# Causal attention in a small language-model tower: exponential sums from the activation engine, inverse sums folded into the matrix that turns the weights, and scores taken two sequences ahead

## The chip, the cores and the metric

The kernel runs on one core of one Trainium2 chip. A core has five engines with a queue each, which talk by semaphores: TensorE (PE; its weight loads are listed apart as PEld), VectorE (DVE), ScalarE (ACT), GpSimd (POOL) and SyncE (SP), which here issues transfers. The metric is the device time of the whole program in microseconds (us). The kernel before was timed three times: median 3362.6 us, 3355.08 to 3363.53.

## The reference

64 sequences of 256 tokens with 64 channels pass an embedding, attention over rows, a block of causal attention and dense experts, a state-space block and sparse experts. Only the causal attention is touched by the change. Cut to what matters:

```
h = _rmsnorm(x, ln1_w)
q = (h @ wq.T)   # 4 heads of 16
k = (h @ wk.T)   # 2 heads, each used by two query heads
v = (h @ wv.T)
q = q * cos + _rotate_half(q) * sin
k = k * cos + _rotate_half(k) * sin
scores = einsum('bhtd,bhsd->bhts', q, k) / sqrt(16)
scores = where(causal, scores, -1e30)
att = softmax(scores, axis=-1)
y = einsum('bhts,bhsd->bhtd', att, v)
x = x + y @ wo.T
```

## The kernel before, in words

`causal_attention` (line 733 on) handles one sequence of 256 tokens in each step, and writes each engine's program separately in the function `step(b, r, at)` of that engine. In step b an engine does the late work on sequence b and the early work on sequences up to b+5, so that several sequences are in flight. `steps` (line 782) writes the first 6 steps one by one, the next 56 as a hardware loop of 14 rounds with 4 steps in each (`ROUND` = 4; the loop's branch is line 790), and the last 3 one by one. The order within each engine is fixed by that text; engines meet only at semaphores. `need` puts a wait on a semaphore and counts it in a second semaphore (`kit.hold`, line 99). In the loop, the number waited for is computed from the loop register.

What a step does, in the names of the code:

- SP loads the rows `H` of a sequence. DVE (lines 865, 867) subtracts the mean: `cen`. ACT (line 919) squares it with `accum_out`, which gives sums `st`; DVE (883, 884) makes `var`; POOL (815 to 820) raises it to the power -0.5 and makes `u`; PE (1009) turns `u` over, ACT (895) copies it out as `ht`, and PE (956 to 960, `project`) makes q, k and v in the PSUM tiles `ps_a`, `ps_b`. DVE (856 to 859) applies the rotary tables, POOL (825) adds the two halves of `k`.
- `scores` (PE, 936 to 943): the mask and q times k for the 4 heads into `ps_s`, which is 4 banks of PSUM and has one copy only. A query block of 128 tokens sees 128 keys, the second block sees 256. So the columns of a head are 128 and 256. `scores` of a sequence waits for `exps` of the one before it, as `ps_s` must have been read.
- DVE takes the maxima `mx` (844, 845) and their negative `nm` (847). ACT takes the exponentials into `E`: 4 of 128 columns (907), and 4 of 256 columns (912). Between these two groups ACT copies out a turned block (899, `turned(2, 2)`).
- `turn` (PE, 948) turns a block of `E` over, query by key to key by query, for 4 heads, with `pe.transpose` and an identity, into `ps_t`. There are three blocks g = 0, 1, 2. ACT copies blocks 0 and 2 into `ET` (899), DVE block 1 (851).
- `attend` (PE, 963 to 976): `v` times `ET`, and `ones` times `ET`, which gives the sums of the exponentials. DVE takes their reciprocal for 128 columns (875), and multiplies (877): `yt`. PE (1001) multiplies by the output weights, and DVE (872) adds the result to the rows `X2`.

On PE, a step is: scores of sequence b+1, turns 0 and 1 of sequence b, `project` of b+3, turn 2 of b, `attend` of b, the output product of b-1, and the turning of `u` of b+4. On ACT it is: `ht` of b+3, block 0 of b, the 128-column exponentials of b+1, block 2 of b, the 256-column exponentials of b+1, squares of b+5.

The stage behind it, `dense_experts`, is written without a loop.

Of the kernel before, what the change touches and what calls it, by code (L numbers as in the profile page):

```python
# [25 lines left out]
ALU = mybir.AluOpType  # L26
# [3 lines left out]
P = 128  # L30
# [10 lines left out]
class Kit:  # L41
# [11 lines left out]
    def sb(self, ctx, name, shape, dt=F32):  # L53
        return ctx.enter_context(self.nc.sbuf_tensor(name, shape, dt))
# [678 lines left out]
def causal_attention(nc, kit, wts, h1, H, X2):  # L733
# [6 lines left out]
    with ExitStack() as c:  # L740
# [3 lines left out]
        wa, wb, wo, ropeq, ropek = wts.qkv_a, wts.qkv_b, wts.causal_o, wts.ropeq, wts.ropek  # L744
        identb = sb("identb4", [P, P], BF16)
        mask = sb("mask", [P, P], BF16)
        ones = sb("ones4", [P, 48])
        cen = sb("cen4", [P, 2, 2, D])
        sq = sb("sq4", [P, 2, D])
        u = sb("u4", [P, 2, 2, D])  # L750
# [8 lines left out]
        v = sb("v4", [P, 4, 2, 4, 48])  # L759
        mx = sb("mx4", [P, 2, 4])  # L760
        nm = sb("nm4", [P, 2, 4])
        E = sb("E4", [P, 2, 4, 3 * P])
        ET = sb("ET4", [P, 3, 4, P])
        rsum = sb("rsum4", [P, P])
        yt = sb("yt4", [P, P])
        ps_s = kit.ps(c, "ps_s", [P, 4, 512])
        ps_t = kit.ps(c, "ps_t4", [P, 2, 4, P])
        ps_a = kit.ps(c, "ps_a4", [P, 512])
        ps_b = kit.ps(c, "ps_b4", [P, 512])
        names = ("rows_in cen_ready sq_ready var_ready u_ready ht_done ht_out proj q_out k_half k_out v_out scores nm_ready "  # L770
                 "exps t_done t_outa t_outd y_done yt_out o_done o_out mask_ready").split()
        s = {n: sem(n + "_4") for n in names}
        block = kit.block(c)
        SCALE = 16 ** -0.5
        AHEAD, BEHIND, ROUND = 5, 1, 4

        def need(eng, name, value):

            if not isinstance(value, int) or value > 0:
                kit.hold(eng, s[name], value)  # L780

        def steps(eng, step):

            def at(b, n):
                return not isinstance(b, int) or 0 <= b + n < SEQ
            first = 1
            loops = (SEQ - AHEAD - first) // ROUND
            for b in range(-AHEAD, first):
                step(b, b % ROUND, at)
            with eng.Fori(0, loops) as i:  # L790
                for r in range(ROUND):
                    step(i * ROUND + first + r, (first + r) % ROUND, at)
            for b in range(first + loops * ROUND, SEQ + BEHIND):
                step(b, b % ROUND, at)

        @block.sync
# [7 lines left out]
        @block.gpsimd  # L804
        def _(pool):
            pool.memset(half[:], -0.5)
            pool.drain()

            def step(b, r, at):
                if at(b, 4):  # L810

                    n = b + 4
                    need(pool, "var_ready", n + 1)
                    need(pool, "ht_done", n)
                    pool.tensor_tensor(rs[:], var[:], half[:], ALU.pow)  # L815
                    pool.drain()
                    mid = cen[:, (r + 4) % 2]
                    pool.tensor_tensor(X2[:, bass.ds(n * 2, 2), :], mid, bcast(rs[:, 0], D), ALU.mult)
                    pool.tensor_tensor(u[:, :, 0], mid, bcast(rs[:, 1], D), ALU.mult)
                    pool.tensor_tensor(u[:, :, 1], mid, bcast(rs[:, 1], D), ALU.mult).then_inc(s["u_ready"], 1)  # L820
                if at(b, 3):

                    n = b + 3
                    need(pool, "k_half", n + 1)
                    pool.tensor_tensor(k[:, (r + 3) % 2], kt[:, 0], kt[:, 1], ALU.add).then_inc(s["k_out"], 1)

            steps(pool, step)

        @block.vector
        def _(dve):  # L830
            dve.sem_inc(s["rows_in"], 16)
            dve.sem_inc(s["o_out"], 1)
            dve.memset(v[:], 0.0)
            dve.memset(ones[:], 0.0)
            dve.drain()
            dve.memset(ones[:, 16:32], 1.0)
            dve.tensor_copy(identb[:], ident[:])
            dve.tensor_copy(mask[:], maskf[:])
            dve.drain().then_inc(s["mask_ready"], 1)

            def step(b, r, at):
                if at(b, 1):
                    need(dve, "scores", b + 2)
                    dve.tensor_reduce(mx[:, 0], ps_s[:, :, 0:P], AX_X, ALU.max)
                    dve.tensor_reduce(mx[:, 1], ps_s[:, :, LEN:2 * LEN], AX_X, ALU.max)
                    dve.drain()
                    dve.tensor_scalar(nm[:], mx[:], -SCALE, None, ALU.mult).then_inc(s["nm_ready"], 1)
                if at(b, 0):
                    need(dve, "t_done", b * 3 + 2)
                    need(dve, "y_done", b)  # L850
                    dve.tensor_copy(ET[:, 1], ps_t[:, 1]).then_inc(s["t_outd"], 1)
# [20 lines left out]
                    dve.tensor_tensor(xx, xx, ps_b[:, 384:512].rearrange("p (t d) -> p t d", t=2), ALU.add).then_inc(s["o_out"], 1)  # L872
                if at(b, 0):
                    need(dve, "y_done", b + 1)
                    dve.reciprocal(rsum[:], ps_t[:, 1, 1])
                    dve.drain()
                    dve.tensor_tensor(yt[:], ps_t[:, 1, 0], rsum[:], ALU.mult).then_inc(s["yt_out"], 1)
                if at(b, 5):
                    n = b + 5
                    need(dve, "sq_ready", n + 1)  # L880
# [8 lines left out]
        def _(act):  # L889
            def step(b, r, at):  # L890
# [10 lines left out]
                if at(b, 0):  # L901
                    need(act, "y_done", b)
                    turned(0, 1)
                if at(b, 1):
                    need(act, "nm_ready", b + 2)
                    for h in range(4):
                        act.activation(E[:, (r + 1) % 2, h, 0:P], ps_s[:, h, 0:P], ACT.Exp, bias=nm[:, 0, h:h + 1], scale=SCALE)
                if at(b, 0):
                    turned(2, 2)
                if at(b, 1):  # L910
                    for h in range(4):
                        e = act.activation(E[:, (r + 1) % 2, h, P:3 * P], ps_s[:, h, LEN:2 * LEN], ACT.Exp, bias=nm[:, 1, h:h + 1], scale=SCALE)
                    e.then_inc(s["exps"], 1)
                if at(b, 5):
                    n = b + 5
# [9 lines left out]
        def _(pe):  # L925
# [19 lines left out]

            def turn(r, g):
                for h in range(4):
                    mm = pe.transpose(ps_t[:, g % 2, h, :], E[:, r % 2, h, P * g:P * g + P], ident[:])
                mm.then_inc(s["t_done"], 1)

            def project(n):
# [11 lines left out]
            def attend(n, r):  # L963
                for t, g, keys in ((0, 0, 0), (1, 1, 0), (1, 2, 1)):
                    if g == 0:
                        need(pe, "v_out", n + 1)
                        need(pe, "t_outd", n + 1)
                    if g == 2:
                        need(pe, "t_outa", n * 2 + 2)
                    at = slice(16 - 16 * t, 48 - 16 * t)  # L970
                    for what in range(2):
                        for h in range(4):
                            w = slice(32 * h, 32 * h + 32)
                            left = ones[:, at] if what else v[:, r % 4, keys, h, at]
                            mm = pe.matmul(ps_t[w, 1, what, :], left, ET[:, g, h, :], start=(g == 0 and what == 0), stop=(g == 2), tile_position=(0, 32 * h), **skip)
                mm.then_inc(s["y_done"], 1)

            def step(b, r, at):
                if at(b, 1):
                    scores(b + 1, r + 1)  # L980
                if at(b, 0):
                    need(pe, "exps", b + 1)
                    need(pe, "t_outa", b * 2)
                    turn(r, 0)
                    need(pe, "yt_out", b)
                    turn(r, 1)
# [1579 lines left out]
```

## Time and profile before

| | |
|---|---|
| median of 3 runs | 3362.6 us |
| profiled execution | 3359.64 us |
| its span | 3357.7 us |
| causal attention in the span | about 734 to 1234 us |
| PE busy over the span | 2329.8 us (69%) |
| DVE busy | 1936.5 us (58%) |
| ACT busy | 1179.4 us (35%) |
| POOL busy | 1438.2 us (43%) |

The profile follows one execution. A busy share is an average over stages with different limits, so for this change only the stage of causal attention is read. Matmul rows overlap each other, because PE starts one while the last still drains: how long a matmul occupies the engine is the distance between starts, not the length of a row. The same holds, less strongly, for ACT and DVE. The profiled execution took 1.9 us more than its span, and lies 3.0 us under the median.

### The profile page before, as it was taken

What the parts mean: (1) busy time and instruction counts of PE and PEld (TensorE: products, weight loads), DVE (VectorE), ACT (ScalarE), POOL (GpSimd) and SP (SyncE); (2) the same over time, 40 slices, a digit from 0 to 9 for tenths busy, and PEclk for the clock granted to TensorE, in tenths of its full rate; (3) what the DMA queues carried; (4) which work ended last, traced back from release to release, by engine and by line L of the source; (5) the groups of instructions that cost most, each with busy time, mean ns of one, the idle gap of its engine ahead of it and who ended that gap; (6) DMA issues with size and microseconds to landing.
All of it is one profiled execution on the core that took longest, in us unless ns stands there. A gap on an engine that the chain in (4) does not pass through costs nothing. (4 is left out here: it accounts for less than half of the span.)

```text
span 3357.7 us, 62925 instructions
## 1 busy us (share of the span) xinstructions
PE 2329.8 (69%) x17860; PEld 1480.9 (44%) x17868; DVE 1936.5 (58%) x4611; ACT 1179.4 (35%) x2349; POOL 1438.2 (43%) x1574
## 2 busy tenths in 40 slices
PE   2656658978888869999999954545333331799990
PEld 1434335756666653333333322212123220788880
DVE  2222233438888867777777658888878883011115
ACT  0222212216666643334344346666611110122220
POOL 6777772013333323333333210000007777577771
PEclk9778778989999989999999976766555555555555
DMA  3122122421000004344433512122200000445545
GB/s 70 50 62 59 53 62 86 125 80 30 13 0 0 0 11 96 85 85 85 85 85 85 192 50 88 66 110 75 90 26 25 26 25 26 109 127 129 132 109 150
DMA packets 231184, 240.11 MB, mean 72 GB/s; under 512 B 128411, under 2 KB 171705, under 8 KB 221823
## 3 DMA queue, kind: packets, MB, share of 16 engines
q1 hardware_dynamic: 156031, 180.51, 19.8%
q0 software_dynamic: 30720, 29.62, 3.6%
q10 hardware_dynamic: 44288, 28.32, 3.0%
q8 instruction: 57, 0.93, 0.1%
q14 instruction: 88, 0.72, 0.1%
HBM read 176.46 MB, written 64.03 MB: 72 GB/s over the span
## 5 line engine op out<-in xcount | busy, mean ns | idle before, releaser
L283 POOL DMA_INDIRECT gath<-in_emb,rows_now x384 | 395.1, 1029 | 128.6 <-issue 128.6
L2351 POOL DMA_INDIRECT ys_dram<-y,to x320 | 314.6, 983 | 129.0 <-issue 93.2
L1308 ACT ACTIVATE gate<-ps_g 128x512 f32<-128x512 f32 (+2 forms) x352 | 210.0, 597 | 352.8 <-PE ps_u L1370 277.3
L2021 POOL DMA_INDIRECT xs_dram<-rows,slot_now x256 | 263.5, 1029 | 113.8 <-issue 113.5
L1369 PE MATMUL ps_g<-flt,dense_up 64*128 64x512 f32 x512 | 268.8, 625 | 26.6 <-DVE hid L1244 26.6
L1370 PE MATMUL ps_u<-xw,dense_up 64*128 64x512 f32 x512 | 269.8, 628 | 0.0
L1151 POOL TENSOR_TENSOR hid<-up,wide_r 126x512 f32<-126x512 f32 (+1 forms) x96 | 125.4, 1309 | 250.7 <-DVE up L1244 244.8
L2334 DVE COPY y<-ps_y 128x256 f32<-128x256 f32 x80 | 34.0, 425 | 337.3 <-PE ps_y L2382 337.3
L1244 DVE TENSOR_TENSOR hid<-ps_u,gate 128x512 f32<-128x512 f32 x256 | 171.7, 687 | 98.1 <-ACT gate L1308 71.9
L376 DVE COPY qk<-ps_qk 128x512 f32<-128x512 f32 (+1 forms) x68 | 44.8, 660 | 242.7 <-PE ps_qk L451 242.7
L1567 POOL TENSOR_TENSOR rs<-var,half 128x16 f32<-128x16 f32 x8 | 25.0, 3129 | 360.0 <-DVE var L1722 360.0
L1385 PE MATMUL ps_d<-hid,dense_down 128*64 128x512 f32 x512 | 171.9, 617 | 0.0
L2373 PE MATMUL ps_h<-xt,w 65*128 65x128 f32 x640 | 150.5, 412 | 14.2 <-DMA w<-in_moe_w 11.5
L2382 PEld LDWEIGHTS ps_y<-w,h 128*128 128x128 f32 x640 | 148.7, 319 | 13.1
L2373 PEld LDWEIGHTS ps_h<-xt,w 65*128 65x128 f32 x640 | 136.4, 314 | 30.1 <-issue 28.5
L476 PE MATMUL ps_t<-ident,ys 128*128 128x128 f32 x64 | 17.1, 418 | 187.3 <-DVE ys L370 187.3
L2203 PE MATMUL ps_x<-ident,rows 128*64 128x128 f32 x128 | 30.2, 417 | 161.2 <-DVE rows L2090 161.2
L815 POOL TENSOR_TENSOR rs<-var,half 128x4 f32<-128x4 f32 x64 | 65.2, 1018 | 176.6 <-DVE var L884 175.7
L2382 PE MATMUL ps_y<-w,h 128*128 128x64 f32 x640 | 138.3, 394 | 0.0
L2366 PE MATMUL ps_x<-ident,x 128*64 128x128 f32 x320 | 82.5, 412 | 71.8 <-DMA x<-xs_dram 71.8
L1369 PEld LDWEIGHTS ps_g<-flt,dense_up 64*128 64x128 f32 x512 | 80.7, 185 | 116.1 <-issue 113.9
L459 PEld LDWEIGHTS ps_att<-qk 64*64 64x64 f32 x2048 | 112.6, 135 | 42.5 <-issue 42.5
(379 smaller groups left out, 6344.6 us busy)
## 6 DMA issues: line engine op xcount, KB each, us to landing
wide_x<-wexp SPq DMA_DIRECT2D x64, 512.0 KB, 7.4
wide_r<-wexp SPq DMA_DIRECT2D x256, 84.0 KB
row_values<-v_now SPq DMA_DIRECT2D x16, 1024.0 KB, 4.0
v<-row_values SPq DMA_DIRECT2D x16, 1024.0 KB, 4.8
Bb<-bc_dram SPq DMA_DIRECT2D x16, 1024.0 KB, 4.7
Cb<-bc_dram SPq DMA_DIRECT2D x16, 1024.0 KB, 5.5
w<-in_moe_w ACTq DMA_DIRECT2D x160, 96.0 KB
w<-in_moe_w SPq DMA_DIRECT2D x160, 96.0 KB
```

Source lines behind the costliest of these rows:

```text
L283: pool.indirect_dma_start(gath[:, b, n, t, :], None, a[f"emb{n + 2}"], bass.IndirectOffsetOnAxis(ap=rows_now[:, b, n, t:t + 1], axis=0), b ...
L459: mm = pe.matmul(ps_att[r, p, :], qk[r, p % 2, 0, 64 * s:64 * s + 64], qk[r, p % 2, 1, 64 * s:64 * s + 64], start=False, stop=False, skip_ ...
L1151: pool.tensor_tensor(hid[r, j], up[r, j], wide_r[r, b, j], ALU.mult).then_inc(s["hid_p"], 1)
L1244: dve.tensor_tensor(up[r, j] if j < MIXED else hid[r, j % SL], ps_u[r, j % 3], gate[r, j % 4], ALU.mult).then_inc(s["upped"], 1)
L1308: act.activation(gate[r, j % 4], ps_g[r, j % 3], ACT.Silu).then_inc(s["gated"], 1)
L1369: pe.matmul(g, w13[one, e, :], flt[one, b], start=True, stop=True)
L1370: mm = pe.matmul(u, w13[other, e, :], xw[other, k], start=True, stop=True)
L1385: mm = pe.matmul(ps_d[q], w, hid[r, j % SL], start=(k == 0), stop=(j >= LAST - 1), **skip)
L2021: pool.indirect_dma_start(xs, bass.IndirectOffsetOnAxis(ap=slot_now[:, q, j, t:t + 1], axis=0), rows[:, q, j, t, :], None).then_inc(s["sca ...
L2351: pool.indirect_dma_start(ys.rearrange("p t d -> (p t) d"), bass.IndirectOffsetOnAxis(ap=to[:, b, t:t + 1], axis=0), y[:, b, t, :], None, ...
L2373: mm = pe.matmul(ps_h[:, b % 2, P * t:P * t + P], w[0:D + 1, b, t, 0:HID], xt[:, b % 2, P * t:P * t + P], start=True, stop=True)
L2382: mm = pe.matmul(ps_y[:, b % 2, D * t:D * t + D], h[:, b % 2, P * t:P * t + P], w[:, b, t, HID:HID + D], start=False, stop=True, **skip)
```

## The change

Six edits in `causal_attention`:

1. The exponentials get `accum_out=total`, so that ACT also sums each row of `E` (8 sums for a sequence: 4 heads, 2 query blocks). The matmuls with `ones` and the tile `ones` go.
2. DVE takes the reciprocal of these 8 columns (`share`) in place of the one of 128 columns; `yt` becomes a copy of `ps_t`.
3. POOL multiplies an identity by `share`, twice 4 heads of 128 columns, into `diag`.
4. `turn` becomes a `matmul` of `E` with `diag` in place of `pe.transpose` with the identity: it turns the block and scales it.
5. `scores`, `mx`, `nm` and the exponentials run for sequence b+2 in place of b+1; `E` has 3 buffers in place of 2. `ps_s` keeps its one copy.
6. `steps` writes all steps one by one; there is no loop on PE, ACT, DVE and POOL.

```diff
-        ones = sb("ones4", [P, 48])
...
-        E = sb("E4", [P, 2, 4, 3 * P])
+        E = sb("E4", [P, 3, 4, 3 * P])
...
-        rsum = sb("rsum4", [P, P])
+        total = sb("total4", [P, 3, 2, 4])
+        share = sb("share4", [P, 3, 2, 4])
+        diag = sb("diag4", [P, 2, 2, 4, P])
...
-        AHEAD, BEHIND, ROUND = 5, 1, 4
+        AHEAD, BEHIND, ROUND = 5, 1, 12
...
-            first = 1
-            loops = (SEQ - AHEAD - first) // ROUND
-            for b in range(-AHEAD, first):
-                step(b, b % ROUND, at)
-            with eng.Fori(0, loops) as i:
-                for r in range(ROUND):
-                    step(i * ROUND + first + r, (first + r) % ROUND, at)
-            for b in range(first + loops * ROUND, SEQ + BEHIND):
+            for b in range(-AHEAD, SEQ + BEHIND):
                 step(b, b % ROUND, at)
...
+                if at(b, 1):
+
+                    n = b + 1
+                    need(pool, "share_ready", n + 1)
+                    need(pool, "t_done", (n - 1) * 3)
+                    for half_ in range(2):
+                        d = pool.tensor_tensor(diag[:, (r + 1) % 2, half_], ident[:].unsqueeze(1).to_broadcast([P, 4, P]), bcast(share[:, (r + 1) % 3, half_], P), ALU.mult)
+                    d.then_inc(s["diag_ready"], 1)
...
-                if at(b, 1):
-                    need(dve, "scores", b + 2)
+                if at(b, 2):
+                    need(dve, "scores", b + 3)
...
+                if at(b, 1):
+                    need(dve, "exps", b + 2)
+                    dve.reciprocal(share[:, (r + 1) % 3], total[:, (r + 1) % 3]).then_inc(s["share_ready"], 1)
...
-                    dve.reciprocal(rsum[:], ps_t[:, 1, 1])
-                    dve.drain()
-                    dve.tensor_tensor(yt[:], ps_t[:, 1, 0], rsum[:], ALU.mult).then_inc(s["yt_out"], 1)
+                    dve.tensor_copy(yt[:], ps_t[:, 1, 0]).then_inc(s["yt_out"], 1)
...
-                        act.activation(E[:, (r + 1) % 2, h, 0:P], ps_s[:, h, 0:P], ACT.Exp, bias=nm[:, 0, h:h + 1], scale=SCALE)
+                        act.activation(E[:, (r + 2) % 3, h, 0:P], ps_s[:, h, 0:P], ACT.Exp, bias=nm[:, 0, h:h + 1], scale=SCALE, accum_out=total[:, (r + 2) % 3, 0, h:h + 1])
...
-                        e = act.activation(E[:, (r + 1) % 2, h, P:3 * P], ps_s[:, h, LEN:2 * LEN], ACT.Exp, bias=nm[:, 1, h:h + 1], scale=SCALE)
+                        e = act.activation(E[:, (r + 2) % 3, h, P:3 * P], ps_s[:, h, LEN:2 * LEN], ACT.Exp, bias=nm[:, 1, h:h + 1], scale=SCALE, accum_out=total[:, (r + 2) % 3, 1, h:h + 1])
...
-                    mm = pe.transpose(ps_t[:, g % 2, h, :], E[:, r % 2, h, P * g:P * g + P], ident[:])
+                    mm = pe.matmul(ps_t[:, g % 2, h, :], E[:, r % 3, h, P * g:P * g + P], diag[:, r % 2, min(g, 1), h, :], start=True, stop=True)
...
-                    for what in range(2):
-                        for h in range(4):
-                            w = slice(32 * h, 32 * h + 32)
-                            left = ones[:, at] if what else v[:, r % 4, keys, h, at]
-                            mm = pe.matmul(ps_t[w, 1, what, :], left, ET[:, g, h, :], start=(g == 0 and what == 0), stop=(g == 2), tile_position=(0, 32 * h), **skip)
+                    for h in range(4):
+                        w = slice(32 * h, 32 * h + 32)
+                        mm = pe.matmul(ps_t[w, 1, 0, :], v[:, r % 4, keys, h, at], ET[:, g, h, :], start=(g == 0), stop=(g == 2), tile_position=(0, 32 * h), **skip)
...
-                if at(b, 1):
-                    scores(b + 1, r + 1)
+                if at(b, 2):
+                    scores(b + 2, r + 2)
...
-                    need(pe, "exps", b + 1)
+                    need(pe, "diag_ready", b + 1)
```

PE, in the middle of the stage, from the second half of the turns 0 and 1 to the end of `attend`; line 948 is `turn`, 975 is `attend`. Before:

```order
L948 MATMUL ps_t<-ident,E 128x128 [waits yt_out_4]
L948 MATMUL ps_t<-ident,E 128x128 x3
L956 MATMUL ps_a<-ht,qkv_a 128x256 [waits ht_out_4,v_out_4,o_out_4]
L101 REGISTER_ALU
L948 MATMUL ps_t<-ident,E 128x128 [waits t_outa_4]
L948 MATMUL ps_t<-ident,E 128x128 x3
L975 MATMUL ps_t<-ET,v 32x128 [waits v_out_4,t_outd_4]
L975 MATMUL ps_t<-ET,v 32x128 x3
L975 MATMUL ps_t<-ET,ones 32x128 x4
L975 MATMUL ps_t<-ET,v 32x128 x4
L975 MATMUL ps_t<-ET,ones 32x128 x4
```

And in the changed kernel, where `turn` is line 949 and `attend` 974:

```order
L949 MATMUL ps_t<-diag,E 128x128 [waits yt_out_4]
L949 MATMUL ps_t<-diag,E 128x128 x3
L957 MATMUL ps_a<-ht,qkv_a 128x256 [waits ht_out_4,v_out_4,o_out_4]
L949 MATMUL ps_t<-diag,E 128x128 [waits t_outa_4]
L949 MATMUL ps_t<-diag,E 128x128 x3
L974 MATMUL ps_t<-ET,v 32x128 [waits v_out_4,t_outd_4]
L974 MATMUL ps_t<-ET,v 32x128 x7
L974 MATMUL ps_t<-ET,v 32x128 [waits t_outa_4]
L974 MATMUL ps_t<-ET,v 32x128 x3
```

The groups keep their places; the turns read `diag`, the products with `ones` and the register instruction between the groups are gone (three rows of `project` stand between L956 or L957 and the next row in both, and are left out here).

POOL, in the middle of the stage, one step; `rs` is the power -0.5 of the variance. Before:

```order
L101 REGISTER_ALU
L815 TENSOR_TENSOR rs<-var,half 128x4 [waits var_ready_4,ht_done_4]
L818 ISA
L818 TENSOR_TENSOR X<-cen,rs 128x128
L819 TENSOR_TENSOR u<-cen,rs 128x2x64
L820 TENSOR_TENSOR u<-cen,rs 128x2x64
L825 TENSOR_TENSOR k<-kt 128x256 [waits k_half_4]
```

And in the changed kernel:

```order
L809 TENSOR_TENSOR rs<-var,half 128x4 [waits var_ready_4,ht_done_4]
L812 TENSOR_TENSOR X<-cen,rs 128x128
L813 TENSOR_TENSOR u<-cen,rs 128x2x64
L814 TENSOR_TENSOR u<-cen,rs 128x2x64
L819 TENSOR_TENSOR k<-kt 128x256 [waits k_half_4]
L826 TENSOR_TENSOR diag<-ident,share 128x512 [waits share_ready_4,t_done_4]
L826 TENSOR_TENSOR diag<-ident,share 128x512
```

Two products of 128x512 stand behind `k` of each step, and the next step's `rs` stands behind them.

## Rows read from the trace of the kernel before

**Rows 1.** Stretch: length, busy PE, PEld, DVE, ACT, POOL (instructions), PE clock, DMA, GB/s.
```profile
860.00:920.00 60.00, 53.14 (x809) 41.24 (x809) 51.70 (x122) 37.14 (x121) 23.49 (x42) 1.00 0.04 9
```
**Rows 2.** Timeline, ACT: the 128-column exponentials on both sides of a loop branch.
```profile
913.29 1.14 ACT L907 ACTIVATE E<-ps_s,nm 128x128 f32<-128x128 f32 x4 [1.19 <-DVE nm L847]
...
921.22 1.14 ACT L907 ACTIVATE E<-ps_s,nm 128x128 f32<-128x128 f32 x4 [1.45 <-DVE nm L847]
```
**Rows 3.** Timeline of one step, all engines: start, length, instruction, [idle before, releaser].
```profile
902.10 0.22 PE L936 MATMUL ps_s<-mask,identb 128*128 128x128 bf16 x1
...
902.96 0.61 PE L943 MATMUL ps_s<-k,q 32*128 32x256 f32 x8
...
903.51 1.09 PE L948 MATMUL ps_t<-ident,E 128*128 128x128 f32 x8
...
904.29 0.60 ACT L899 ACTIVATE ET<-ps_t 128x512 f32<-128x512 f32 x1 [1.47 <-PE ps_t L948]
...
904.53 0.48 PE L956 MATMUL ps_a<-ht,qkv_a 64*128 64x256 f32 x1
...
905.59 0.66 PE L948 MATMUL ps_t<-ident,E 128*128 128x128 f32 x4
905.78 0.18 DVE L847 TENSOR_SCALAR nm<-mx 128x8 f32<-128x8 f32 x1
...
906.08 1.14 ACT L907 ACTIVATE E<-ps_s,nm 128x128 f32<-128x128 f32 x4 [1.20 <-DVE nm L847]
...
907.10 0.62 ACT L899 ACTIVATE ET<-ps_t 128x512 f32<-128x512 f32 x1
907.18 0.43 PE L975 MATMUL ps_t<-ET,ones 128*32 128x128 f32 x8
...
907.40 0.43 PE L975 MATMUL ps_t<-ET,v 128*32 128x128 f32 x8
...
907.58 1.60 ACT L912 ACTIVATE E<-ps_s,nm 128x256 f32<-128x256 f32 x4
...
907.99 0.72 POOL L825 TENSOR_TENSOR k<-kt 128x256 f32<-128x256 f32 x1 [1.34 <-DVE kt L858]
...
908.28 0.59 DVE L867 SCALAR_TENSOR_TENSOR cen<-st,H 128x128 f32<-128x128 f32 x1
...
909.32 0.22 PE L936 MATMUL ps_s<-mask,identb 128*128 128x128 bf16 x1
```
**Rows 4.** Timeline, ACT: squares with their accumulator reads, and what follows.
```profile
909.07 0.26 ACT L919 ACTIVATE sq<-cen 128x64 f32<-128x64 f32 x1
909.24 0.19 ACT L919 ACTIVATION_READ_ACCUMULATOR sq<-cen 128x1 f32 x1
909.33 0.24 ACT L919 ACTIVATE sq<-cen 128x64 f32<-128x64 f32 x1
```
**Rows 5.** Groups by line: xcount | busy us, mean ns | idle before.
```profile
L948 PE MATMUL ps_t<-ident,E 128*128 128x128 f32 x768 | 112.4, 283 | 2.1 <-ACT ET L899 0.9 <-DVE yt L877 0.8 <-ACT E L912 0.4
...
L975 PE MATMUL ps_t<-ET,ones 128*32 128x128 f32 x1536 | 82.1, 272 | 0.0
...
L875 DVE RECIPROCAL rsum<-ps_t 128x128 f32<-128x128 f32 x64 | 61.0, 952 | 0.0
```
**Rows 6.** Groups by line and shape: reads of the accumulator, long POOL products, small DVE scaling.
```profile
L919 ACT ACTIVATION_READ_ACCUMULATOR sq<-cen 128x1 f32 x128 | 25.7, 204 | 0.0
...
L1151 POOL TENSOR_TENSOR hid<-up,wide_r 126x512 f32<-126x512 f32 x64 | 85.0, 1329 | 210.4 <-DVE up L1244 207.4 <-PE ps_d L1385 3.0
...
L1192 DVE TENSOR_SCALAR var<-st 128x4 f32<-128x4 f32 x32 | 31.9, 996 | 2.8 <-issue 0.4
```
**Rows 7.** Timeline: `nm` beside `u`, and the first `cen`.
```profile
1009.41 0.43 DVE L847 TENSOR_SCALAR nm<-mx 128x8 f32<-128x8 f32 x1
...
1009.42 0.40 POOL L820 TENSOR_TENSOR u<-cen,rs 128x128 f32<-128x128 f32 x1
...
736.44 0.29 DVE L867 SCALAR_TENSOR_TENSOR cen<-st,H 128x128 f32<-128x128 f32 x1
```

More of the change, by code:

```diff
@@ L770, in causal_attention @@
         names = ("rows_in cen_ready sq_ready var_ready u_ready ht_done ht_out proj q_out k_half k_out v_out scores nm_ready "
-                 "exps t_done t_outa t_outd y_done yt_out o_done o_out mask_ready").split()
+                 "exps share_ready diag_ready t_done t_outa t_outd y_done yt_out o_done o_out mask_ready").split()
         s = {n: sem(n + "_4") for n in names}
@@ L833, in _ @@
             dve.memset(v[:], 0.0)
-            dve.memset(ones[:], 0.0)
             dve.drain()
-            dve.memset(ones[:, 16:32], 1.0)
             dve.tensor_copy(identb[:], ident[:])
@@ L903, in step @@
                     turned(0, 1)
-                if at(b, 1):
-                    need(act, "nm_ready", b + 2)
+                if at(b, 2):
+                    need(act, "nm_ready", b + 3)
                     for h in range(4):
-                        act.activation(E[:, (r + 1) % 2, h, 0:P], ps_s[:, h, 0:P], ACT.Exp, bias=nm[:, 0, h:h + 1], scale=SCALE)
+                        act.activation(E[:, (r + 2) % 3, h, 0:P], ps_s[:, h, 0:P], ACT.Exp, bias=nm[:, 0, h:h + 1], scale=SCALE, accum_out=total[:, (r + 2) % 3, 0, h:h + 1])
                 if at(b, 0):
                     turned(2, 2)
-                if at(b, 1):
+                if at(b, 2):
                     for h in range(4):
-                        e = act.activation(E[:, (r + 1) % 2, h, P:3 * P], ps_s[:, h, LEN:2 * LEN], ACT.Exp, bias=nm[:, 1, h:h + 1], scale=SCALE)
+                        e = act.activation(E[:, (r + 2) % 3, h, P:3 * P], ps_s[:, h, LEN:2 * LEN], ACT.Exp, bias=nm[:, 1, h:h + 1], scale=SCALE, accum_out=total[:, (r + 2) % 3, 1, h:h + 1])
                     e.then_inc(s["exps"], 1)
@@ L970, in attend @@
                     at = slice(16 - 16 * t, 48 - 16 * t)
-                    for what in range(2):
-                        for h in range(4):
-                            w = slice(32 * h, 32 * h + 32)
-                            left = ones[:, at] if what else v[:, r % 4, keys, h, at]
-                            mm = pe.matmul(ps_t[w, 1, what, :], left, ET[:, g, h, :], start=(g == 0 and what == 0), stop=(g == 2), tile_position=(0, 32 * h), **skip)
+                    for h in range(4):
+                        w = slice(32 * h, 32 * h + 32)
+                        mm = pe.matmul(ps_t[w, 1, 0, :], v[:, r % 4, keys, h, at], ET[:, g, h, :], start=(g == 0), stop=(g == 2), tile_position=(0, 32 * h), **skip)
                 mm.then_inc(s["y_done"], 1)
             def step(b, r, at):
-                if at(b, 1):
-                    scores(b + 1, r + 1)
+                if at(b, 2):
+                    scores(b + 2, r + 2)
                 if at(b, 0):
-                    need(pe, "exps", b + 1)
+                    need(pe, "diag_ready", b + 1)
                     need(pe, "t_outa", b * 2)
```

## The prediction

> **What bounds the kernel now.** I read the busy times by stretch first. In 60 us of causal attention PE is busy for 53.14, DVE for 51.70, ACT for 37.14, POOL for 23.49, at a PE clock of 1.00 [rows 1]. No engine is full, so the step is set by a loop of waits, and I looked for it in the timeline of one step. The mask of one sequence starts at 902.10 and that of the next at 909.32: a step is 7.22 us. The 128-column exponentials of two steps with the loop's branch between them stand at 913.29 and 921.22, 7.93 apart [rows 2]. Of four steps three take 7.22 and one takes 7.93, 7.40 in the mean.
>
> Inside the step, with the mask's start as zero [rows 3]: turns 0 and 1 start at 1.41, `project` at 2.43, turn 2 at 3.49 and ends at 4.15; `nm` starts at 3.68, the 128-column exponentials at 3.98, ACT's copy of block 2 at 5.00, the 256-column exponentials at 5.48, and they end at 7.08; the next mask comes 0.14 later. So the loop is scores, maxima, `nm`, exponentials, scores: `ps_s` has one copy, and the next scores must wait until ACT has read it. In that loop ACT is the longest part, 3.10 us. In front of it ACT stands idle for 1.20 us, released by `nm`, which says that the loop binds and not ACT's total. A second chain ends nearly together with it: turn 2 is done at 4.15, and ACT would take it at 5.00 anyway, so PE has 0.85 us to spare, less about 0.12 (a turn's end to ACT's start: four of the eight turns from 903.51 end about 0.66 later, at 904.17, as the four at 905.59 take 0.66, and ACT starts at 904.29). That leaves 0.73.
>
> **The change part by part.** All sums are for one step and against the profiled execution (3359.64 us, span 3357.7; 3.0 under the median of the runs shown, inside their spread of 8).
>
> Reads of the accumulator. Each `accum_out` brings an extra ACT instruction, as the squares show [rows 4, 6]: 8 for a step, 512 in all, mean 204 ns each. All 8 are inside the loop. What one adds is bounded. From above by its length, 0.204: 8 x 0.204 = 1.63. From the start of a read to the next ACTIVATE only 0.09 passes (909.24 to 909.33), since it overlaps: 8 x 0.09 = 0.72. From below: a square of 64 columns with its read takes 0.26 from start to start. The four exponentials of 128 columns take 1.02 up to the next ACT instruction (906.08 to 907.10), 0.255 each. Were this nearly all fixed cost, the read would add almost nothing, so the lower end is 0. I take 0.09, the distance in the row for the same instruction.
>
> Turns. `pe.transpose` of 128x128 is one matmul record: x768 is 64 x 12. An ordinary float32 matmul is two: the products with `ones` are 12 for a sequence and stand as x1536 [rows 5]. So a turn with `diag` is two records. Eight records take 1.02 with the gap to `project` (903.51 to 904.53), 7 distances in a row of 1.09 less one last record of 0.28, 0.116 each. Turns 0 and 1 get 8 records more, 0.93; turn 2 gets 4 more, 0.46. Turn 2 ends at 4.15 + 0.93 + 0.46 = 5.54, ACT can copy block 2 at 5.66 in place of 5.00. The spare 0.73 is gone. Bounds: at no extra record 0; at double for all, 1.39 of PE time, as taken.
>
> Products with `ones`. Three groups of eight records, 0.22 from start to start (907.18, 907.40): 0.66 of PE time less, behind turn 2. They lie beside the exponentials, which end at 7.08 and release the mask, so they give nothing to the loop. But they pay for half of the turns' cost, so PE does not fill the step.
>
> DVE. It loses the reciprocal of 128 columns, mean 952 ns [rows 5], and gets one of 8 columns; the nearest row is `nm`, of 8 columns, at 0.18 [rows 3]. `yt` by copy or by product is alike. That is 0.77 less on an engine which had 8.3 of 60 us idle. The maxima start when scores are done, not when DVE comes free: at 3.68 `nm` is reached with the same 1.8 ahead. It helps only as cover for later waits. From 0 to 0.1 a step; I take 0.
>
> POOL. Two products of 128x512, each like the one of 126x512 at 1.33 [rows 6]: 2.66 more a step. It was busy 23.49 of 60 us, 2.9 a step, so it comes to about 5.6, under 7.4. The inverse sums are ready a whole step early, since scores run two ahead, so `diag` is not waited for. Where POOL's products stand does matter. `k` is made at 5.9 to 6.6 and `diag` follows to about 9.3 or, by the next mask, 1.1; the next `rs` and `u` follow to about 4. So `u` comes later beside DVE's `nm`. Where that happens now, `nm` takes 0.43 in place of 0.18 [rows 3, 7]: 0.25 more inside the loop. Bounds 0 to 0.25 for this; what a long product could do is a rival below.
>
> Loop. One step in four loses 0.71 at the branch; 0.18 a step is gained. Straight code must be fetched all along, and no row here prices that. The nearest is the branch itself: paid again once in four steps it would cost 0.18, and 0 at the other end. I take 0, since `dense_experts` is straight code too.
>
> Sum. Loop over the maxima: 7.22 + 0.72 + 0.25 = 8.19. Loop over the turns: ACT copies block 2 at 5.66, starts the 256-column exponentials 0.48 later at 6.14, needs 1.60 + 4 x 0.09 = 1.96 to 8.10, and the mask comes at 8.24. The two agree at 8.2, against 7.40: 0.82 longer. Over the 63 distances between 64 sequences that is 52 us: 3359.6 + 52 = 3412. I forecast 3412 us; its own range is 3395 to 3430.
>
> The factor of two for a turn rests on the count of records [rows 5], and on their pace: eight records with `ones`, four side by side in the columns of the array, take 0.22, two passes of 0.11 as in a turn. TensorE: Matmul & The Clock Gate of the Trainium skill (section Terms) says that its transpose mode is four times as fast for float32. By that each turn would take four times its present time, and the step would be longer than the forecast's; it is the last rival.
>
> **The rivals.**
>
> Faster: the reads hide. If ACT overlaps a read fully with the next exponential, and PE's turns stay inside the spare 0.73 (their cost is then under 0.73, not 1.39), the loop stays at 7.22 and the branch's 0.18 is gained: 3359.6 - 63 x 0.18 = 3348. For it: ACT instructions do overlap, and the lower bound above. Against it: the 0.09 after each read. It decides at 8 reads = 0.18, 0.023 each: under that it is faster. Between 0.023 and about 0.045 each it comes out within 0.3%.
>
> Cheap turns: a product with `diag` costs as much as `pe.transpose`. Then only the loop over the maxima is left, 7.94 without the meeting of `u` and `nm`: 0.54 x 63 = 34, 3394. For it: the same shape and the same identity-like operand. Against it: the record counts.
>
> Full reads: each costs its 0.204. The loop over the maxima is 7.22 + 1.63 = 8.85, 1.45 more, 91 us: 3451. For it: nothing overlaps if the read must wait for the sum of a long row. Against it: 909.24 to 909.33.
>
> POOL holds DVE. `cen` takes 0.29 alone and 0.59 where POOL's `k` runs, ending 0.16 after it [rows 3, 7]; the small scaling L1192 takes 996 ns in the stage where POOL runs 1.33 us products [rows 6], against 0.18 for `nm`. So a DVE instruction with its inputs in SBUF waits for POOL's. If `diag` takes its turn ahead of the waiting `cen`, `cen` ends near 9.4, the squares 0.6 later, `var` near 10.4 and the maxima near 10.6 by this step's zero, where the scores allow 8.2 + 1.8 = 10.0: 0.6 more, a step of 8.8, 88 us, 3448. Against it: POOL has two waits between `k` and `diag`, which lets `cen` in. The Trainium skill, SBUF — State Buffer (section Who interferes with whom), says that VectorE and GpSimd share a pair of ports by an exclusive lock for a whole instruction; the trace agrees with 0.59 against 0.29.
>
> Four-fold turns: 24 more of 0.116 on PE, 2.8 more a step than forecast, beyond 3550.
>
> **How the numbers follow.** Forecast 0.53; cheap turns 0.10; full reads 0.10; POOL holds DVE 0.12; hidden reads 0.13 (0.07 faster, 0.06 within 0.3%); four-fold turns 0.02. About 0.3% (10 us) is what a measurement of this kernel can tell from no change. Faster 0.07, same 0.06, slower 0.87. The range starts at 3372, where the hidden reads end (0.13 left out), and goes to 3455, past full reads and POOL's hold.
>
> **What would show it.** Right: 512 accumulator reads under the exponentials, with some 0.35 from start to start for 128 columns; turns as x1536; a step of 8.2 in every step, none longer by 0.7; ACT's copy of block 2 waiting for PE; ACT's wait for `nm` as before; no wait for `diag` on PE. Wrong: exponentials at 0.255 a piece in spite of the reads; turns of the same length; `nm`, `var` or `cen` over 1 us; PE gaps released by "issue" in straight code.

## The result

The changed kernel takes 3418.24 us in the median of 4 runs (3416.62 to 3419.52), against 3359.63 for the kernel before, measured with it: a ratio of 1.0176, with a 95% interval of 1.0164 to 1.0189. That is 59 us slower. The forecast was 3412.

### The profile after

The busy times of 60 us in the middle of the stage, in the columns of [rows 1] (length, busy PE, PEld, DVE, ACT and POOL with instructions, clock, DMA, GB/s):

```profile
860.00:920.00 60.00, 54.05 (x647) 42.88 (x646) 41.45 (x111) 39.09 (x169) 35.01 (x51) 1.00 0.04 10
```

DVE has lost 10 us of work in 60, POOL has gained 12, ACT 2, PE 1. No engine is full, as before, and the clock is at its full level. So the answer is again in one step. The timeline of the changed kernel (start, length, engine, line, operation; idle before and what ended it):

```profile
904.94 0.22 PE L937 MATMUL ps_s<-mask,identb 128*128 128x128 bf16 x1 [0.52 <-ACT E L913]
...
906.34 2.05 PE L949 MATMUL ps_t<-diag,E 128*128 128x128 f32 x16
...
908.32 0.48 PE L957 MATMUL ps_a<-ht,qkv_a 64*128 64x256 f32 x1
...
908.49 0.17 DVE L847 TENSOR_SCALAR nm<-mx 128x8 f32<-128x8 f32 x1
...
908.79 0.37 ACT L908 ACTIVATE E<-ps_s,nm 128x128 f32<-128x128 f32 x1 [0.56 <-DVE nm L847]
...
909.05 0.19 ACT L908 ACTIVATION_READ_ACCUMULATOR E<-ps_s,nm 128x1 f32 x1
...
909.15 0.36 ACT L908 ACTIVATE E<-ps_s,nm 128x128 f32<-128x128 f32 x1
...
909.38 1.16 PE L949 MATMUL ps_t<-diag,E 128*128 128x128 f32 x8
...
910.67 0.60 ACT L900 ACTIVATE ET<-ps_t 128x512 f32<-128x512 f32 x1 [0.37 <-PE ps_t L949]
...
911.16 0.47 ACT L913 ACTIVATE E<-ps_s,nm 128x256 f32<-128x256 f32 x1
...
911.30 0.59 DVE L870 SCALAR_TENSOR_TENSOR cen<-st,H 128x128 f32<-128x128 f32 x1
...
911.70 2.09 POOL L826 TENSOR_TENSOR diag<-ident,share 128x512 f32<-128x512 f32 x2
...
912.87 0.23 ACT L913 ACTIVATION_READ_ACCUMULATOR E<-ps_s,nm 128x1 f32 x1
...
913.23 0.22 PE L937 MATMUL ps_s<-mask,identb 128*128 128x128 bf16 x1 [0.51 <-ACT E L913]
```

Read beside [rows 3]. From mask to mask it is 8.29 us, where it was 7.22. Turns 0 and 1 are 16 records, and `project` starts 1.98 behind their start, not 1.02. Turn 2 ends at 910.54, 5.60 into the step, not 4.15. Now ACT waits 0.37 for it at 910.67: in the kernel before, ACT went from the first exponentials straight to this copy. The exponentials of 128 columns stand 0.36 apart (908.79, 909.15), not 0.255. The last read ends at 913.10, 0.13 ahead of the next mask, and the mask was released by ACT. That is the whole loop: turns, copy of block 2, 256-column exponentials with their reads, next scores.

The waits over 400 us say the same (engine and line that waited, for whom: us in total, times, longest):

```profile
ACT ET L900 <- PE ps_t L949: 115.8, 97, 2.0
...
ACT E L908 <- DVE nm L847: 27.6, 49, 0.6
```

There are two waits of `ET` a step, where one of them did not exist before; the wait for `nm` is down from 1.2 to 0.56 a step, since block 0 now reaches ACT about 0.5 later in the step. And the groups that answer to [rows 5]:

```profile
L949 PE MATMUL ps_t<-diag,E 128*128 128x128 f32 x1536 | 206.0, 284 | 0.0
...
L850 DVE RECIPROCAL share<-total 128x8 f32<-128x8 f32 x64 | 13.0, 203 | 0.5 <-issue 0.3 <-ACT E L913 0.2
```

The turns are 1536 records in place of 768. The reciprocal is 13.0 us in place of 61.0.

### The profile page after: what moved, and what is told of

The parts are those of the page before. It is cut to its first block and busy times, and to the rows that moved or that the text cites. A ratio compares the mean times of both kernels' runs of the same rounds, so it can differ in the third digit from the quotient of the medians.

```text
span 3417.0 us, 61053 instructions
## 1 busy us (share of the span) xinstructions
PE 2371.9 (69%) x17100; PEld 1519.5 (44%) x17100; DVE 1891.8 (55%) x4609; ACT 1230.2 (36%) x2861; POOL 1572.8 (46%) x1702
## 5 line engine op out<-in xcount | busy, mean ns | idle before, releaser
L949 PE MATMUL ps_t<-diag,E 128*128 128x128 f32 x1536 | 206.0, 284 | 0.0
L949 PEld LDWEIGHTS ps_t<-diag,E 128*128 128x128 f32 x1536 | 182.0, 192 | 27.4 <-issue 20.9
L2372 PE MATMUL ps_h<-xt,w 65*128 65x128 f32 x640 | 142.3, 395 | 12.9 <-DMA w<-in_moe_w 10.2
L2381 PEld LDWEIGHTS ps_y<-w,h 128*128 128x128 f32 x640 | 140.5, 303 | 12.3
L2372 PEld LDWEIGHTS ps_h<-xt,w 65*128 65x128 f32 x640 | 129.3, 299 | 25.6 <-issue 23.0
L826 POOL TENSOR_TENSOR diag<-ident,share 128x512 f32<-128x512 f32 x128 | 133.3, 1060 | 5.8 <-DVE share L850 5.8
L2331 DVE CAST to<-x 128x4 uint32<-128x4 f32 x80 | 14.5, 181 | 216.9 <-DMA ys_dram<-y,to 211.4
```

The lines of the kernel that those rows point to most:

```text
L826: d = pool.tensor_tensor(diag[:, (r + 1) % 2, half_], ident[:].unsqueeze(1).to_broadcast([P, 4, P]), bcast(share[:, (r + 1) % 3, half_], P ...
L949: mm = pe.matmul(ps_t[:, g % 2, h, :], E[:, r % 3, h, P * g:P * g + P], diag[:, r % 2, min(g, 1), h, :], start=True, stop=True)
L2372: mm = pe.matmul(ps_h[:, b % 2, P * t:P * t + P], w[0:D + 1, b, t, 0:HID], xt[:, b % 2, P * t:P * t + P], start=True, stop=True)
L2381: mm = pe.matmul(ps_y[:, b % 2, D * t:D * t + D], h[:, b % 2, P * t:P * t + P], w[:, b, t, HID:HID + D], start=False, stop=True, **skip)
```

## The experiments

Step lengths below are distances between the starts of the first 128-column exponentials, all read off the timelines. There are 63 of them; where 62 are counted, the first one, in which the pipeline still fills, is left out. Every ratio is against the kernel before, in the same series of runs.

### Each half alone, taken out of the changed kernel

Without the reads:

```diff
-  act.activation(E[...], ps_s[:, h, 0:P], ACT.Exp, ..., accum_out=total[:, (r + 2) % 3, 0, h:h + 1])
+  act.activation(E[...], ps_s[:, h, 0:P], ACT.Exp, ...)
```

(and the same for the 256-column ones).

> The changed kernel without accum_out on the exponentials (the sums are a constant 1, so the weights are not normalised); all else as it is. Turn theory (ACT's copy of block 2 waits for PE, only the four reads behind it lie in the loop): the step falls from 8.30 to 7.94, near 3396 us. Rival, the reads' loop over the maxima binds with all eight: 8.30 - 0.70 = 7.60, near 3374.

Measured: 3392.55 us, ratio 1.0099 (1.0082 to 1.0115). Most steps take 7.93. That is the turn theory: only the four reads behind the copy of block 2 are in the loop that binds, 8.295 - 7.93 = 0.365, 0.091 each. Had all eight been in it, 7.60 would have come out.

Turns against the identity:

```diff
-  mm = pe.matmul(ps_t[:, g % 2, h, :], E[...], diag[:, r % 2, min(g, 1), h, :], start=True, stop=True)
+  mm = pe.transpose(ps_t[:, g % 2, h, :], E[...], ident[:])
```

> The changed kernel with turns by transpose against the identity (one record each in place of two); sums, reciprocals and diagonals are still made, but the scale is left out of the result. Turn theory: the loop over the maxima is left, 7.22 + 8 x 0.09 = 7.92, near 3394 us. Rival, PE's records cost nothing because PE has time to spare: no change, 3418.

Measured: 3402.44 us, ratio 1.0126 (1.0109 to 1.0143), 8 us above what was expected. Most steps take 7.81 to 7.82, under the 7.92 of the theory; the next run shows where the 0.11 come from. But 11 of 62 are at 8.8 to 9.0, and 5 more behind some of these at 8.65. Two stretches of this kernel show what differs, the first an ordinary step, the second a long one (columns as in the stretch above):

```profile
904.00:911.00 7.00, 5.62 (x74) 4.22 (x75) 4.83 (x14) 4.59 (x21) 4.91 (x7) 1.00 0.00 0
911.50:919.50 8.00, 6.31 (x66) 4.62 (x68) 4.79 (x13) 4.90 (x23) 4.91 (x7) 0.79 0.01 3
```

The granted clock has a mean of 0.79 in the long one: for a part of it PE ran at 1.2 GHz and not at 2.4. Ahead of it PE had stood idle, 0.65 us for `ET` of block 1, 0.56 for block 2, 0.52 for the exponentials. These idle times alone do not mark a long step: 0.65, 0.55 and 0.52 also stand ahead of the mask at 939.76, whose step is an ordinary one. Whether PE's idle time has to do with it is tested below, by filling it.

Both taken out at once:

> The changed kernel with neither: no accum_out (sums are a constant 1) and turns against the identity; the scale is left out. It keeps the straight code, the shorter DVE work, POOL's diagonals and the missing products with ones. Theory: back to a step of 7.22, near 3350 us, since what DVE and PE save lies outside the loop of scores, maxima and exponentials. Rival, DVE's reciprocal was in a loop that ended together with it, and the step falls below 7.22: under 3340. Second rival, POOL's diagonals cost something by themselves: above 3360.

Measured: 3350.85 us, ratio 0.9978 (0.9968 to 0.9987), 6 us under the straight-code kernel below (3357.16), with intervals that just meet. The mean step is 7.22, as the theory had it, but by luck: nearly all steps are of two kinds, 7.07 to 7.18 and 7.28 to 7.33. What differs is how long `nm` takes on DVE, beside POOL's `u`. First a step of 7.29, then one of 7.10:

```profile
862.14 0.40 POOL L814 TENSOR_TENSOR u<-cen,rs 128x128 f32<-128x128 f32 x1
862.18 0.38 DVE L848 TENSOR_SCALAR nm<-mx 128x8 f32<-128x8 f32 x1
```

```profile
955.94 0.40 POOL L813 TENSOR_TENSOR u<-cen,rs 128x128 f32<-128x128 f32 x1
956.17 0.20 DVE L848 TENSOR_SCALAR nm<-mx 128x8 f32<-128x8 f32 x1
```

Both times `nm` ends 0.02 or 0.03 behind the product that POOL was at when it started. It takes 0.17 where POOL has nothing running and up to 0.42 elsewhere. In 52 of 63 steps the step is 6.90 to 6.91 plus the length of `nm`; nothing else moves it. The same meeting is in nearly every step of the straight-code kernel before (median of `nm` 0.32), and not in the changed kernel (median 0.17):

```profile
909.91 0.40 POOL L812 TENSOR_TENSOR u<-cen,rs 128x128 f32<-128x128 f32 x1
910.01 0.32 DVE L840 TENSOR_SCALAR nm<-mx 128x8 f32<-128x8 f32 x1
```

So the loop over the maxima has two lengths that hang on DVE and POOL: about 7.24 with the meeting and 7.09 without. With eight reads the second gives 7.09 + 0.72 = 7.81, as in the kernel with turns against the identity.

DVE's reciprocal was not wholly outside the loop either. In the looped kernel before, the first maxima start 1.78 behind the mask of [rows 3] (902.10), right behind DVE's other work:

```profile
902.34 0.95 DVE L875 RECIPROCAL rsum<-ps_t 128x128 f32<-128x128 f32 x1
903.37 0.29 DVE L877 TENSOR_TENSOR yt<-ps_t,rsum 128x128 f32<-128x128 f32 x1
903.70 0.17 DVE L883 TENSOR_SCALAR var<-st 128x2 f32<-128x2 f32 x1
903.78 0.16 DVE L884 TENSOR_SCALAR var<-st 128x2 f32<-128x2 f32 x1
903.88 0.69 DVE L844 TENSOR_REDUCE mx<-ps_s 128x4 f32<-128x512 f32 x1
```

In the changed kernel they start 1.65 behind it (906.59 after 904.94). What the change saves on DVE (0.77 a step) and on PE (0.66) is thus worth at most about 0.14 a step in this loop, and in this run the meeting of `nm` and `u` took more than that back in 23 of 63 steps.

### The clock: work added, time gained

The products with `ones` are put back into the kernel with turns against the identity. Nobody reads them.

```diff
-  for h in range(4):
-      mm = pe.matmul(ps_t[w, 1, 0, :], v[...], ET[:, g, h, :], ...)
+  for what in range(2):
+      for h in range(4):
+          left = ones[:, at] if what else v[...]
+          mm = pe.matmul(ps_t[w, 1, what, :], left, ET[:, g, h, :], ...)
```

> The kernel with turns against the identity, with the products with ones put back (nobody reads them); the scale is left out of the result. Without them its steps were 7.81 us, but 14 or so were 8.9 with a granted clock of 0.81 in them. Clock theory: PE, given 0.66 us more of work in each step, keeps its full clock, all steps take 7.8, and the kernel is faster for the added work, by about 15 us: near 3387. Rival, the long steps come from fetching straight code: 3402, no change. Rival, the added work counts: above 3402.

Measured: 3388.25 us, ratio 1.0095 (1.0079 to 1.0112), 14 us faster by the medians than the same kernel without them, 10 by the ratios, as the two were timed in different series. The four runs of the one lie between 3386 and 3392, of the other between 3397 and 3405; the intervals of the ratios just meet, at 1.011. Nearly all steps take 7.81 and none is over 8.2, but for the first two (8.46). The same 400 us in the kernel without the products, and then in the one with them:

```profile
800.00:1200.00 400.00, 318.35 (x3756) 231.97 (x3757) 279.56 (x744) 261.29 (x1145) 242.59 (x346) 0.94 0.03 7
```

```profile
800.00:1200.00 400.00, 341.30 (x5128) 259.65 (x5123) 287.99 (x769) 268.85 (x1177) 250.75 (x358) 1.00 0.03 8
```

PE busy goes from 318 to 341, the clock from 0.94 to 1.00. In the run with both costs taken out, where the same PE work fills a shorter step of 7.22, the clock over the same 400 us is 1.00 as well. Both kernels are straight code, and this one has more instructions, so fetching is not the cause of the long steps. The run also gives the loop over the maxima undisturbed: 7.81, where the changed kernel has 8.295. So the turns cost 0.48 a step on top of that loop, and the 0.58 from the 7.23 of the straight-code kernel to 7.81 are 0.72 of reads less the 0.15 by which `nm` is shorter.

### Each half alone, put onto the kernel before

First the loop alone: the kernel before with its steps written one by one, as the changed kernel's are.

> The kernel before with its steps written one by one and nothing else changed. Branch theory: the one step in four that took 7.93 us takes 7.22 like the others, 0.18 a step, so about 11 us less than the kernel before, near 3348 us. Rival, fetching straight code costs what the branch did: no change, 3360.

Measured: 3357.16 us, ratio 0.9996 (0.9986 to 1.0005). No change, against the 11 us expected. Its stage is shorter, by less than was expected: most steps take 7.23 or 7.24 and the 7.9 at every fourth is gone, but 9 of 62 take 7.34 to 7.9, and the mean is 7.27, against 7.37 before. That is 6 us. They do not arrive in the total: in the profiled execution the next stage took about 6 us more with the same code. That execution was also the slowest of its ten (3363.29). What takes the 6 us back is not settled.

The reads alone, on that kernel:

```diff
-  act.activation(E[...], ps_s[:, h, 0:P], ACT.Exp, ...)
+  act.activation(E[...], ps_s[:, h, 0:P], ACT.Exp, ..., accum_out=total[:, (r + 1) % 3, 0, h:h + 1])
```

> The kernel before with straight code and accum_out on the eight exponentials; the sums go to a tile that nobody reads. Theory: all eight reads lie in the loop of scores, maxima and exponentials at 0.087 each, so the step goes from 7.23 to 7.93, near 3393 us. Rival, a read costs its whole 0.204: 8.86 and 3450. Rival, ACT's idle time hides the reads: no change, 3358. If PE falls to its lower clock in some steps, as in the kernel with turns against the identity, up to 15 us more.

Measured: 3400.84 us, ratio 1.0131 (1.0115 to 1.0148). Most steps take 7.95 or 7.96 against 7.235: 0.72 for eight reads, 0.090 each, as in the changed kernel. `nm` meets `u` in both kernels of this comparison (median 0.31 and 0.32). The time is 7 us over the forecast because that was counted from 3349 us (0.70 x 63 = 44 under 3393), and the straight-code kernel takes 3357; the clock is full.

The turns alone, on that kernel:

```diff
-  mm = pe.transpose(ps_t[:, g % 2, h, :], E[...], ident[:])
+  mm = pe.matmul(ps_t[:, g % 2, h, :], E[...], ident[:], start=True, stop=True)
```

> The kernel before with straight code and its turns as ordinary matmuls with the identity (two records each). Theory: turn 2 ends at 5.54 in the step and ACT's copy of block 2 moves from 5.0 to 5.66, the 256-column exponentials end at 7.74, so the step is 7.9 to 8.0, near 3394 us. Rival, the page's factor of four: beyond 3550. Rival, only the spare time of PE is used up: 3358.

Measured: 3400.37 us, ratio 1.0125 (1.0108 to 1.0142), with steps of 7.93. The forecast of 3394 us was counted from 3349 too. ACT waits for PE twice a step here too. But this run cannot tell the wait from PE's fullness, as its stretch shows:

```profile
860.00:920.00 60.00, 59.98 (x866) 49.85 (x867) 48.63 (x114) 36.19 (x119) 20.77 (x36) 1.00 0.05 11
```

With the `ones` still there PE is busy for 59.98 of 60. Two limits meet at 7.9. The factor of four for a turn, the last rival of the prediction, is out: with it the step would be above 10.

Against the straight-code kernel (3357.2) each half costs about 43 us alone, and both cost 61. They do not add, since half of the reads sit ahead of the copy of block 2, where ACT now waits for PE: in steps, 0.72 and 0.70 alone and 1.06 together, 0.36 less than the sum, which is four reads of 0.09.

### What else the change added

POOL's diagonals for the first two sequences only:

```diff
+  if n < 2:
       for half_ in range(2):
           d = pool.tensor_tensor(diag[...], ident[...], bcast(share[...], P), ALU.mult)
       d.then_inc(s["diag_ready"], 1)
+  else:
+      pool.sem_inc(s["diag_ready"], 1)
```

> The changed kernel with POOL's diagonals made for the first two sequences only; later steps send the semaphore alone and reuse them, so the scale is wrong from sequence 2 on. Theory: POOL's 2.09 us a step lie beside other work, no change, 3416 us, with the step at 8.30. Rival, POOL's products hold DVE where it matters (cen at 0.59, var): faster, down to 3400.

Measured: 3418.91 us, ratio 1.0183 (1.0164 to 1.0202), steps of 8.29. POOL's work is free where it stands.

Turn 2 ahead of `project`:

```diff
+  need(pe, "t_outa", b * 2 + 1)
+  turn(r, 2)
   project(b + 3)
-  need(pe, "t_outa", b * 2 + 1)
-  turn(r, 2)
   attend(b, r)
```

> The changed kernel with turn 2 written ahead of project on PE, all else and the result as they are. Turn theory: block 2 is ready 1.05 us sooner, so the turns leave the loop and the one over the maxima is left, 7.9 a step: near 3392 us. Rival, PE's own work fills the step (54 us busy of 60): no change, 3417. Rival, project is now late and k is not ready for the next scores: between the two.

Measured: 3450.37 us, ratio 1.0282 (1.0265 to 1.0299), steps of 8.82. All three expectations missed: it is slower than the changed kernel by 32 us. The waits over 400 us:

```profile
ACT ET L900 <- PE ps_t L949: 105.3, 46, 2.3
...
PE ps_b L1000 <- DVE v L862: 49.6, 45, 1.4
...
PE ps_t L949 <- POOL diag L826: 21.2, 46, 0.5
```

ACT's second wait for a turn is gone (46 times, not 97), so that part was right. But `project` now stands behind all three turns, and PE waits in every step for `diag`, which it never did in the changed kernel. The timeline shows the loop, from turns to turns:

```profile
907.34 3.13 PE L949 MATMUL ps_t<-diag,E 128*128 128x128 f32 x24 [0.37 <-POOL diag L826]
...
910.40 0.48 PE L957 MATMUL ps_a<-ht,qkv_a 64*128 64x256 f32 x1
...
911.82 0.42 DVE L859 TENSOR_TENSOR q<-ps_a,ropeq 128x256 f32<-128x256 f32 x1 [1.50 <-PE ps_b L961]
...
913.09 0.72 POOL L819 TENSOR_TENSOR k<-kt 128x256 f32<-128x256 f32 x1 [3.41 <-DVE kt L861]
...
913.76 2.09 POOL L826 TENSOR_TENSOR diag<-ident,share 128x512 f32<-128x512 f32 x2
...
916.15 3.13 PE L949 MATMUL ps_t<-diag,E 128*128 128x128 f32 x24 [0.37 <-POOL diag L826]
```

The turns delay `project`, DVE waits for `project`, POOL's `k` waits for DVE, `diag` stands behind `k` on POOL, and the next turns wait for `diag`: 8.81 from start to start. So POOL's two products, free in the changed kernel, are in the loop here, because `k` comes late. A second circle stands close under it: the output product (line 1000) waits until DVE has taken `v` out of the shared `ps_b`, and the next scores stand behind it on PE. By the 0.37 that PE still waits for `diag` after those scores, an estimate for this circle alone is 8.44. The expectation had named a late `k`, but as a delay for the next scores.

The timeline shows one more thing:

```profile
915.01 0.87 DVE L884 TENSOR_SCALAR var<-st 128x2 f32<-128x2 f32 x1 [0.34 <-ACT sq L920]
```

`var` takes 0.87 where it takes 0.17 in the changed kernel, and ends 0.03 behind POOL's `diag` (915.85). This is the hold that was a rival for the changed kernel. It exists, and needs another phase to strike. The Trainium skill, SBUF — State Buffer (section Who interferes with whom), says that DVE and POOL share a pair of ports by an exclusive lock for a whole instruction, and this row agrees; the run with the diagonals made for two sequences only shows that the hold costs the changed kernel nothing.

### A version that beats both

If the loop of scores, maxima and exponentials binds, ACT's part must be cut. This is tried on the kernel before, in straight code. One maximum for the four heads of a row gives the same softmax, as long as no head's scores lie so far under the others' that their exponentials vanish. Then the four heads go in one instruction.

```diff
-  for h in range(4):
-      act.activation(E[:, (r + 1) % 2, h, 0:P], ps_s[:, h, 0:P], ACT.Exp, bias=nm[:, 0, h:h + 1], scale=SCALE)
+  act.activation(E[:, (r + 1) % 2, :, 0:P], ps_s[:, :, 0:P], ACT.Exp, bias=nm[:, 0:1], scale=SCALE)
...
-  for h in range(4):
-      e = act.activation(E[:, (r + 1) % 2, h, P:3 * P], ps_s[:, h, LEN:2 * LEN], ACT.Exp, bias=nm[:, 1, h:h + 1], scale=SCALE)
+  for h in (0, 2):
+      e = act.activation(E[:, (r + 1) % 2, h:h + 2, P:3 * P], ps_s[:, h:h + 2, LEN:2 * LEN], ACT.Exp, bias=nm[:, 1:2], scale=SCALE)
```

> The kernel before with straight code, one maximum for the four heads of a row, and so one exponential instruction of 4x128 columns in place of four, and two of 512 columns in place of four of 256; the softmax is the same. ACT's part of the loop falls by about 1.2 us (1.02 to 0.48, 1.60 to 0.95). First theory, the loop of scores, maxima and exponentials is the only one that binds: 6.0 to 6.6 a step, near 3310 us. Second theory, a loop over DVE's copy of block 1 ends together with it (nm, copy, attend 1.33, output product, turning of u, next mask: 7.2): near 3355, no change beside the straight-code kernel's 3357. I hold the second likelier.

Measured: 3336.78 us, ratio 0.9937 (0.9918 to 0.9956), steps of 6.94. Neither theory held; it lies between them, faster than the second allowed and far from the first. Its waits over 350 us:

```profile
PE ps_t L967 <- DVE ET L844: 32.1, 50, 1.0
...
ACT sq L911 <- DVE cen L860: 20.8, 50, 0.7
```

ACT now waits for DVE behind the exponentials, and PE waits 0.63 a step for DVE's copy of block 1. So a second loop does stand close behind the first, 0.3 under it and not level with it. It runs through DVE: the sum onto `X2`, which waits for the output product, then the reciprocal (0.95), `yt`, the maxima, `nm` and the copy of block 1, for which PE waits; DVE comes late to the maxima here, 1.76 behind the mask. To shorten that too, ACT copies block 1:

```diff
-  dve.tensor_copy(ET[:, 1], ps_t[:, 1]).then_inc(s["t_outd"], 1)
...
   turned(0, 1)
+  need(act, "t_done", b * 3 + 2)
+  act.activation(ET[:, 1], ps_t[:, 1], ACT.Copy).then_inc(s["t_outd"], 1)
```

> The same, and ACT, which has the time now, copies block 1 ahead of the exponentials in place of DVE after nm. Then attend starts as soon as turn 2 is done, and both loops are shorter. Both theories: about 6.6 a step, where PE's own work (6.5) ends; near 3316 us. Rival, something else holds the step at 7.2: 3355. Rival, ACT's copies now delay the exponentials: above 3340.

Measured: 3324.55 us, ratio 0.9900 (0.9881 to 0.9919), steps of 6.77, 33 us under the kernel before and 94 under the changed one. The step is 0.17 above the forecast, the time 9 us. The busy times over the 350 us:

```profile
800.00:1150.00 350.00, 332.54 (x5159) 260.42 (x5156) 297.09 (x722) 224.74 (x566) 147.72 (x259) 1.00 0.04 9
```

PE is busy for 95% of it, DVE for 85%. Starting the 128-column exponentials after the first of the two maxima was not tried; DVE and ACT would then read the same bank of `ps_s` at once, and no run here shows what that does.

## Why the prediction was right, and where it was not

The step to the loop held. That the stage is set by scores, maxima, exponentials and `ps_s`, and not by an engine's total, is what the runs show: 2.09 of POOL's work moved the changed kernel's step by nothing, 0.66 of PE's moved it only through the clock, and 0.72 of reads moved it by 0.72 where nothing else bound.

The reads: forecast 0.09 each, measured 0.090 (on the kernel before) and 0.091 (in the changed one). Their place too: eight in the loop over the maxima, four in the loop over the turns.

The turns: two records each, forecast 1.39 more of PE, turn 2 done at 5.54, measured 5.60; ACT's copy at 5.66, measured 5.73; mask at 8.24, measured 8.29. The step before was 7.37 in the mean over the stage and not 7.40, since the last few are shorter. 63 times 0.92 is 58, and 59 was measured; the forecast had 0.82 and 52, so it came out 6 us low.

What failed is the term for `nm`. The sum added 0.25 to the loop over the maxima for its meeting with POOL's `u`, and so both loops came out at 8.2. In the trace of the changed kernel `nm` takes 0.17 at 908.49; `u` had ended. The meeting exists, but the other way round: it is in the straight-code kernel before (0.32) and gone after the change. The prediction also took it that the maxima start as early as they can; in [rows 3] they started 0.13 late, behind DVE's reciprocal and product. That loop is 7.81 (the kernel with turns against the identity and `ones`), not 8.19. The turns' loop alone binds. The sum did not suffer, and that is luck: the loop with the wrong term was not the one that binds. POOL's products were also put too high, at 1.33 each: two take 2.09.

One of the signs named ahead failed too: ACT's wait for `nm` was to stay as it was, and it fell from 1.20 to 0.56 a step, because ACT now waits longer for block 0 ahead of it.

The branch failed as well. The sum took 7.40 down to an even 7.22 and then added; written one by one, the kernel before has 7.27 in the mean and no gain in the total (0.9996).

Of the rivals: cheap turns and full reads are out by the counts and distances; POOL's hold did not strike in the changed kernel; hidden reads are out. The clock was not among them. It would have mattered had the turns been cheap, as it took 10 to 14 us in the kernel where they are.

## What to carry to other kernels

When a single-copy PSUM tile closes a loop through several engines, price a change by what it puts into or takes out of that loop. Two costs that lie in different branches of it do not add, and work taken off a busy engine beside it is worth only what it held up in the loop: here 0.14 of 0.77. Work that is free where it stands can close a loop of its own when another engine's order is changed, as `diag` did. A sum that comes for free with an exponential is an extra ACT instruction each time, and a matmul that scales while it turns is two records for float32 where a transpose is one. Before trusting that less work on PE is faster, look at its granted clock.

## What the runs showed of the hardware

- In one kernel PE fell to its lower level in some steps (mean granted clock 0.94 over 400 us), after idle times of 0.5 to 0.65 us in the step ahead, which ordinary steps have ahead of them too. With unread products added the clock stayed at 1.00 and the kernel was 10 to 14 us faster.
- Reading ACT's accumulator behind an exponential is listed at 203 to 214 ns in the mean, and costs 0.09 us, since the next exponential starts under it (read 909.05 to 909.24, next start 909.15).
- A DVE scaling of 128x2 took 0.87 us beside a POOL product of 128x512, and 0.17 alone. One of 128x8 took 0.17 to 0.42, and ended 0.02 to 0.03 behind the POOL product of 128x128 that ran when it started.
- POOL's product of 128x512 with both operands spread took 1.06 us in the mean, under the 1.33 of an ordinary one of 126x512.
- The kernel before, written out as straight code, has no long step at a fixed place, but irregular ones, 0.1 to 0.6 us longer, 9 of 62; the changed kernel, straight code too, has none after its first three steps.
